# A gather queue's lead over its consumers cut from six groups to three in a graph network kernel

## The edit

`LEAD = 3` takes the place of `RING` (6) in the Pool's wait. Before the gathers of group g the Pool now waits for the message, or in the plain passes the sum, of group g-3; before, it waited for that of group g-6. The buffer keeps its six slots.

```diff
 RING = 6
 LONG = 12
 THREE = 3
+LEAD = 3
 CREDIT = 16
...
                 for g in range(NG):
                     at, ago = At(g), At(g - 1) if g else None
-                    pool.wait_ge(used, done(g + (ps_.gather if ps_.scaled else ps_.every) - RING))
+                    pool.wait_ge(used, done(g + (ps_.gather if ps_.scaled else ps_.every) - LEAD))
                     for j in range(ITEMS):
```

## The program it belongs to

```python
# layer 0: edge softmax weights, then
messages = norm[:, None] * x[from_]
return segment_sum(messages, to_, num_segments=n)
# layer 1, two AGNN rounds
cos = sum(nh[src] * nh[dst], axis=-1);  e = beta * cos
m = segment_max(e, dst);  ee = exp(e - m[dst]);  p = ee / segment_sum(ee, dst)[dst]
h = relu(segment_sum(h[src] * p[:, None], dst))
# layers 2 and 3: rows of a table (node, relation) -> h @ W[relation]
out = segment_sum(table[src, etype], dst)
```

## The kernel as it stood

| | value |
|---|---|
| median time of the runs | 13334.91 us |
| profiled execution: its time, its span | 13360.48 us, 13358.7 us |
| granted TensorE clock | 0.503 |
| PE / DVE / ACT / POOL busy | 58% / 40% / 18% / 71% |
| gathers of the edge and AGNN passes | 2192.4 to 9051.2 us |
| gathers of the first plain pass | 9127.0 to 11224.3 us |
| gathers of the second plain pass | 11256.3 to 13346.8 us |
| share of the Pool's gather line in the chain that ended last | 43% |
| PE busy between 5000 and 8400 us | 2995.78 of 3400 us |
| POOL busy between 5000 and 8400 us | 2255.58 of 3400 us |

### One profiled run, no edit

The page is one execution under the profiler, slowest core; times in us unless marked ns, Lnnn a source line. Parts: engine busy times, 40 slices in busy tenths (PEclk is TensorE's granted clock), DMA queues, the critical chain, the costliest instruction groups (busy, mean ns, idle before and its releaser), DMA issues.

```text
span 13358.7 us, 121333 instructions
## 1 busy us (share of the span) xinstructions
PE 7709.1 (58%) x36449; PEld 6210.9 (46%) x36524; DVE 5355.2 (40%) x12172; ACT 2442.8 (18%) x5914; POOL 9448.0 (71%) x9933
## 2 busy tenths in 40 slices
PE   8330001444444999999888888885555555444444
PEld 2220001333333888887777777774333333333333
DVE  6990001333333666666555555553222222222221
ACT  0000000000000444444444444441000000000000
POOL 5777776777776777777666666665777776777777
PEclk5555555555555555555555555555555555555555
DMA  1000001111112222222322222222222222111112
GB/s 36 5 15 10 5 5 41 27 27 27 27 27 26 52 52 51 52 52 51 50 56 54 53 53 53 53 51 37 50 50 49 50 49 52 27 27 27 27 27 26
DMA packets 430141, 505.98 MB, mean 38 GB/s; under 512 B 235856, under 2 KB 245584, under 8 KB 417584
## 3 DMA queue, kind: packets, MB, share of 16 engines
q0 software_dynamic: 317504, 279.59, 12.7%
q1 hardware_dynamic: 97730, 214.09, 4.6%
q10 hardware_dynamic: 14316, 4.81, 0.2%
HBM read 397.49 MB, written 94.54 MB: 37 GB/s over the span
## 4 chain that ended last, share of the span: by engine, by line
POOL 51%; issue 19%; PE 17%; DVE 6%; DMA 6%; ACT 1%; DVEq 1%; SPq 0%; POOLq 0%
POOL Z L653 43%; POOL bins_dst L629 8%; PE ps L1512 6%; PE ps L1477 4%; DMA Z<-table,pd 3%; DVE pd L1059 2%; DMA Z<-table_a,pd 1%; DVE pay_d L1173 1%; PE ps L1484 1%; PE ps L1487 1%; PE ps L1546 1%; PE ps L1502 1%; PE ps L1434 1%; PE ps L1432 1%; PE ps L1497 1%
## 5 line engine op out<-in xcount | busy, mean ns | idle before, releaser
L653 POOL DMA_INDIRECT Z<-table,pd x4986 | 4717.9, 946 | 2158.2 <-issue 1420.8
L1528 PE MATMUL ps<-Z 128*128 128x65 f32 x9972 | 2343.0, 422 | 3350.5 <-DVE Z L1165 1205.0
L1528 PEld LDWEIGHTS ps<-Z 128*128 128x128 f32 x9972 | 2186.4, 329 | 3686.4 <-DVE Z L1165 1314.2
L629 POOL DMA_INDIRECT bins_dst<-slot_d x1612 | 1581.4, 981 | 590.7 <-issue 488.7
L653 POOL DMA_INDIRECT Z<-table_a,pd x1662 | 1572.7, 946 | 600.3 <-issue 492.5
L653 POOL DMA_INDIRECT Z<-table_b,pd x1662 | 1572.7, 946 | 549.9 <-issue 506.9
L1104 DVE TENSOR_TENSOR Z<-ps,pd 128x768 f32<-128x768 f32 x831 | 794.9, 957 | 2864.2 <-PE ps L1528 2856.3
L1512 PE MATMUL ps<-Z 128*128 128x65 f32 x6648 | 1564.0, 422 | 0.0
L1477 PE MATMUL ps<-pay_d,Z 128*128 x6648 | 1533.1, 421 | 24.5 <-ACT Z L705 24.5
L1512 PEld LDWEIGHTS ps<-Z 128*128 128x128 f32 x6648 | 1459.6, 329 | 186.5 <-issue 185.0
L1477 PEld LDWEIGHTS ps<-pay_d,Z 128*128 128x128 f32 x6648 | 1486.1, 333 | 24.8 <-issue 24.8
(11 more groups left out here) (238 smaller groups left out, 8153.0 us busy)
## 6 DMA issues: line engine op xcount, KB each, us to landing
pay_d<-locals_ SPq DMA_DIRECT2D x92, 1152.0 KB, 6.5
Z<-table,pd POOLq DMA_INDIRECT x4986, 2.4
table_b<-pay_d SPq DMA_DIRECT2D x192, 256.0 KB, 2.4
Z<-table_a,pd POOLq DMA_INDIRECT x1662, 2.4
Z<-table_b,pd POOLq DMA_INDIRECT x1662, 2.4
bins_dst<-slot_d POOLq DMA_INDIRECT x1612, 2.1
table_a<-kept SPq DMA_DIRECT2D x94, 256.0 KB, 2.5
slot_d<-pay_d SPq DMA_DIRECT2D x62, 91.0 KB, 1.9
```

Source lines behind the costliest of these rows:

```text
L629: nc.gpsimd.indirect_dma_start(bins_dst, bass.IndirectOffsetOnAxis(ap=slot_d[0:LANES, s, c, FIELDS:FIELDS + 1], axis=0), slot_d[0:LANES, s ...
L653: nc.gpsimd.indirect_dma_start(rows[:, at.slot, j, 0:width], None, ps_.table, bass.IndirectOffsetOnAxis(ap=pdi[:, g * ITEMS + j, ps_.colum ...
L1528: last = mm(p_pair[:, at.three, bass.ds(offset_of(at, j), ROW)], hot_d[:, at.three, j, :], given, start=False, stop=j == ITEMS - 1)
```

## Timing with the edit

New time over old: 1.0056, so slower.

The kernel became slower: 13411.38 us against 13335.28 us, the medians of 8 runs each, a ratio of 1.0056 with a 95% interval of 1.0045 to 1.0067, so 76 us. The profiled execution took 13433.07 us with a span of 13431.3 us (before 13360.48 and 13358.7 us), at the same granted TensorE clock of 0.503, which of its two levels is that of 1.2 GHz.

The account below looks back on a forecast made before the run. The Pool was taken to bound the edge, plain and first AGNN passes, TensorE the second AGNN pass. 13335 us plus 28 (23 in the first AGNN pass, 5 in the second) gave 13363 us, range 13332 to 13435 us.

Parts of the forecast that it names:

- its upper end: Both AGNN passes: a larger loss of 1 us per block would give 13430 us; the range ended at 13435 us.
- The new path (messages, gathers, multiplication): First AGNN pass: messages of g-3, gathers of g, multiplication of g ask 14.65 us per two turns; the Pool gives 15.0.
- It does not fit where a block delays the exponential: First AGNN pass: where a block's work delays the exponential, the Pool loses 1.0 us, once in six groups, 46 times.
- Part of it hides in a later wait for landing: First AGNN pass: part of the Pool's loss at blocks hides in a later landing wait; half counted, 23 us.
- In the edge and plain passes nothing should move: Edge and plain passes: groups used within 3 to 6 us of landing, credit needed after 15 us; no loss.
- In the second AGNN pass TensorE sets the pace: Second AGNN pass: VectorE has 2.9 us per wait for TensorE's sums; 5 us counted for slow landings meeting a block.
- The strongest way to the other side: Whole kernel: TensorE's and landing waits hide every loss; time stays at 13335 us or a few below.

## Afterwards

### Why the prediction was right in direction and low in size

The change limits how far the Pool's gathers run ahead of their consumers. It cost 76 us (ratio 1.0056). Some 51 of the 76 us lie in the first AGNN pass, and 42 of these have the main cause: ScalarE's table load of 1.28 us before the exponential, once per finished block of nodes, makes one turn's messages late, and with a lead of three groups the Pool waits for exactly these messages and has no slack. With three groups in that pass alone the kernel lost 45 us; with the block's square root left out, and so the two table loads with it, the same pass lost 8.6 us to the shorter lead instead of 50.8. These some 9 us are small waits of the ordinary turns. The second cause, 22 us, is the start of the edge pass, where three groups fewer are fetched while VectorE waits for the node rows; with three groups in the edge pass alone the kernel lost 22 us.

The forecast was 28 us, 13363 us in all, and the range reached from 13332 to 13435 us. The measured loss lies inside it because the range was wide: its upper end stood for a block's 1 us lost in both AGNN passes, which is not what happened, and nothing in it stood for the start of the edge pass. Step by step:

- *The new path (messages, gathers, multiplication) just fits in the first AGNN pass's ordinary turns: 14.65 us asked, 15.0 us given.* Nearly right. In 30 of those 231 groups the Pool did wait, 0.56 us in the mean and 17 us in all. With a fourth group all waits for messages in this pass cost 0.1 us.
- *It does not fit where a block delays the exponential: 1.0 us, 46 times.* Right: 45 us in 44 waits, 1.03 us each, before the groups that wait for those turns. The reason, which the forecast did not give, is the table load: without the root 1.9 us were left of the 45.
- *Part of it hides in a later wait for landing, so half counts, 23 us.* This step failed, and it is the first half of the miss: the pass lost 50.8 us, and only some 8 us of 62 came back. The half was set without a row behind it. It would hide if the moment at which the late landing ends were fixed, but that moves with the delay: the wide load of edge positions that holds the gathers up is issued behind the block's row store. In one block before, it was issued at 5505.48 us and the held gather started at 5512.43, 6.95 us later; in one block after, at 5554.84 and 5561.80, 6.96 us later. Over all blocks of the pass in which a gather was held, the median of this time was 6.68 us before (41 blocks) and 6.82 us after (44), and the wide load was issued 0.38 us after the store in the median of both. No run moved this load away.
- *In the edge and plain passes nothing should move.* Right for the plain passes (-2.7 and -1.9 us) and for the edge pass after its first ten groups. It failed at the edge pass's start, and that is the second half of the miss, 22 us. The forecast had worked with the steady state alone. The lead is also what the Pool can fetch while its consumers have not begun: there each group taken away costs its full 7.5 us, as four groups showed, with a wait of 29.84 us between 14.58 (six) and 36.92 (three).
- *In the second AGNN pass TensorE sets the pace and VectorE's 2.9 us of slack hides the wait, 5 us in all.* Right: +3.9 us, although the Pool waits for messages before nearly every group there, 40 us more in all than before (488 to 528 us). VectorE waited 60 us more for rows and 60 us less for TensorE's sums (832 to 773 us), so its slack took the delay up.
- *The strongest way to the other side, that all of it hides.* It did hide in the second AGNN pass; in the first the Pool itself sets the pace, and of 62 us it regained 11.

The two missed terms are 28 us (50.8 against 23) and 21 us (20.7 against 0); with the 28 us forecast they make 77 us, against 76 measured.

### What to carry to other kernels

In this kernel the depth of the queue had to cover three things, each read at its own place: the steady turn, the one turn in several that is longer (here by one table load), and the start of a pass, where the producer can work and the consumer can't yet. A mean over a pass hides the second and third. Where the producer set the pace, most of what it waited was lost (51 of 62 us); where a consumer did, 40 us of added waits cost 4 us.

### What the runs showed of the hardware that was not expected

One gather's step on the Pool, start to start, was 1.251 us in five of the eight profiled executions and 1.248 us in three (three groups in the first AGNN pass alone, and the two without the block's square root), each with 944 or 947 ns median for one gather. Over 8310 gathers that is some 25 us, as large as the smaller effects here, so a difference of a few us between the same pass of two executions says little, on one chip too. What sets it stayed open. With three groups in the first AGNN pass alone the profiled execution had the short step and took 13398.48 us, the other four executions of that kernel 13420.98 to 13434.71 us. The shorter step may also be part of the 21 us by which the kernel without the root was faster than before with six groups, which I can't explain in full: its first AGNN pass was 12 us shorter than in the profile before, though the Pool and not ScalarE sets its pace.
